# One float32 matmul a block for residual and gate logits, and a reordered tail, in an attention and mixture-of-experts layer

## What was changed

A tile `back_and_gates` holds the identity (128 columns) and the centred gate weights (8 columns) side by side. One ordinary float32 matmul a block of 128 tokens replaces transpose and logits matmul, two blocks in each of two banks; `copy_r` takes each bank's rows and logits out by two copies. In the tail `out_ready` counts tiles and no longer groups, `finish_last(0)` and `last_rstd(0)` stand ahead of group 5's work, `store_last(0)` stands in iteration 6 ahead of `finish_rows`, and the bias matmuls of the second dense batch wait for one `last_step` and no longer for four.

```diff
+        back_and_gates = sb("back_and_gates", [P, C + E], F32)
...
+        residual_at = [t[:, 0:2 * (C + E)].rearrange("p (t c) -> p t c", c=C + E) for t in t_bank]
...
+            pool.tensor_copy(back_and_gates[:, 0:C], ident[:, :])
...
             def send_out(n):
-                pool.wait_ge(out_ready, n + 1)
                 for k in group_tiles(n):
+                    pool.wait_ge(out_ready, k + 1)
                     pool.indirect_dma_start(out, bass.IndirectOffsetOnAxis(xs[:, k, C:ROW].bitcast(U32), 0),
...
             for n in range(GROUPS):
+                if n == 5:
+                    last_rstd(0)
                 second_rstd(n)
                 send_out(n)
-                if n == 5:
-                    last_rstd(0)
...
             def transpose_out():
+
                 for i in range(NT):
-                    t = slice(i * P, (i + 1) * P)
-                    last = pe.transpose(t_bank[0][:, t], rT[:, t], ident[:, :])
+                    last = pe.matmul(residual_at[i // 2][:, i % 2, :], rT[:, i * P:(i + 1) * P], back_and_gates[:, :],
+                                     start=True, stop=True)
                 last.then_inc(yt_psum, 1)
-                for i in range(NT):
-                    last = pe.matmul(logits_at[:, i, :], rT[:, i * P:(i + 1) * P], wg_centred[:, :], start=True, stop=True)
-                last.then_inc(logits_psum, 1)
...
-                    pe.wait_ge(r_copied, d + 1)
+                    pe.wait_ge(r_copied, 2 * d + 1)
                 transposes(0, p % 2, [(0, 3, j) for j in range(4)])
                 if d >= 0 and p == 1:
-                    pe.wait_ge(logits_copied, d + 1)
+                    pe.wait_ge(r_copied, 2 * d + 2)
...
-                    pe.wait_ge(last_step, 4 * last)
+                    pe.wait_ge(last_step, last)
...
             def copy_r(d):
                 dve.wait_ge(yt_psum, d + 1)
-                tiles = t_bank[0][:, :].rearrange("p (t c) -> p t c", c=C)
-                if d in DENSE:
-                    dve.tensor_copy(x1_last[:, DENSE.index(d), :, :], tiles).then_inc(r_copied, 1)
-                else:
-                    if d > 0:
-                        dve.wait_ge(rows_sent, 16 * NT * d)
-                    dve.tensor_copy(x1[:, :, 0:C], tiles).then_inc(r_copied, 1)
-                dve.wait_ge(logits_psum, d + 1)
-                dve.tensor_copy(raw_logits[:, :, :], logits_at).then_inc(logits_copied, 1)
+                rows = x1_last[:, DENSE.index(d), :, :] if d in DENSE else x1
+                if d not in DENSE and d > 0:
+                    dve.wait_ge(rows_sent, 16 * NT * d)
+                for n in range(2):
+                    two = slice(2 * n, 2 * n + 2)
+                    dve.tensor_copy(rows[:, two, 0:C], residual_at[n][:, :, 0:C])
+                    dve.tensor_copy(raw_logits[:, two, :], residual_at[n][:, :, C:C + E]).then_inc(r_copied, 1)
...
             def finish_rows(n):
                 dve.wait_ge(rstd2_ready, n + 1)
                 for k in group_tiles(n):
-                    last = dve.tensor_scalar(out_sb[:, k, :], r2[:, k, :], aggr2[:, k, 0:1], rstd2[:, k:k + 1],
-                                             ALU.subtract, ALU.mult)
-                last.then_inc(out_ready, 1)
+                    dve.tensor_scalar(out_sb[:, k, :], r2[:, k, :], aggr2[:, k, 0:1], rstd2[:, k:k + 1],
+                                      ALU.subtract, ALU.mult).then_inc(out_ready, 1)
...
             for n in range(1, GROUPS + 1):
+                if n == 6:
+                    finish_last(0)
                 second_stats(n - 1)
                 if n == 1:
                     normalise_last(B - 1)
-                if n == 6:
-                    finish_last(0)
...
+                if n == 6:
+                    store_last(0)
                 finish_rows(n - 1)
-                if n == 8:
-                    store_last(0)
```

More of the change, by code:

```diff
@@ L68, in layer @@
         wg_raw = sb("wg_raw", [P, E], F32)
-        wg_centred = sb("wg_centred", [P, E], F32)
+        back_and_gates = sb("back_and_gates", [P, C + E], F32)
         bg_sb = sb("bg_sb", [P, E], F32)
@@ L185, in layer @@
         j_bank = bank[7]
-        logits_at = t_bank[1][:, 0:NT * E].rearrange("p (t e) -> p t e", e=E)
+        residual_at = [t[:, 0:2 * (C + E)].rearrange("p (t c) -> p t c", c=C + E) for t in t_bank]
         counts_at = t_bank[1][:, 0:(NT + 1) * E]
@@ L274, in layer @@
         r_copied = sem("r_copied")
-        logits_psum = sem("logits_psum")
-        logits_copied = sem("logits_copied")
         stats_ready = sem("stats_ready")
@@ L785, in spread @@
                 if j == 0:
-                    pe.wait_ge(r_copied, B)
-                    pe.wait_ge(logits_copied, B)
+                    pe.wait_ge(r_copied, 2 * B)
                 if j >= 2:
@@ L878, in copy_y @@
                 if not (count == 1):
-                    act.wait_ge(logits_psum, count - 1)
+                    act.wait_ge(yt_psum, count - 1)
                 act.activation(rT[:, :], from_bank[:, :], ACT.Copy).then_inc(y_copied, 1)
@@ L1033, in copy_r @@
                 dve.wait_ge(yt_psum, d + 1)
-                tiles = t_bank[0][:, :].rearrange("p (t c) -> p t c", c=C)
-                if d in DENSE:
-                    dve.tensor_copy(x1_last[:, DENSE.index(d), :, :], tiles).then_inc(r_copied, 1)
-                else:
-                    if d > 0:
-                        dve.wait_ge(rows_sent, 16 * NT * d)
-                    dve.tensor_copy(x1[:, :, 0:C], tiles).then_inc(r_copied, 1)
-                dve.wait_ge(logits_psum, d + 1)
-                dve.tensor_copy(raw_logits[:, :, :], logits_at).then_inc(logits_copied, 1)
+                rows = x1_last[:, DENSE.index(d), :, :] if d in DENSE else x1
[5 more added lines that the diff above has]
+                    dve.tensor_copy(raw_logits[:, two, :], residual_at[n][:, :, C:C + E]).then_inc(r_copied, 1)
             def first_stats(d):
                 rows = x1_last[:, DENSE.index(d), :, :] if d in DENSE else x1
-                dve.wait_ge(r_copied, d + 1)
+                dve.wait_ge(r_copied, 2 * d + 2)
                 for i in range(NT):
@@ L1183, in step @@
                     dve.wait_ge(centred_psum, 1)
-                    dve.tensor_copy(wg_centred[:, :], t_bank[1][:, 0:E]).then_inc(centred, 1)
+                    dve.tensor_copy(back_and_gates[:, C:C + E], t_bank[1][:, 0:E]).then_inc(centred, 1)
                 if b > 0:
```

## The computation

```python
x = L0_attn_x                                   # (8, 512, 128), 16 heads of 64, float32
x = _layernorm(x + causal_attention(x) @ w_o)   # softmax over keys, per head
xf = x.reshape(-1, 128)
logits = xf @ Wg + bg                           # 8 experts
idx = argmax(softmax(logits), axis=-1)
h = gelu(einsum('th,ehi->tei', xf, W1) + b1)
y = einsum('tei,eih->teh', h, W2) + b2
out = y[token, idx[token]]                      # each token takes its one expert
x = _layernorm(x + out)
```

## The kernel as it stood

| what | value |
|---|---|
| median of 3 runs | 783.75 us (782.94 to 783.94) |
| profiled execution | 784.79 us, span in the trace 782.9 us |
| TensorE busy | 747.8 us, 96% |
| VectorE busy | 566.8 us, 72% |
| ScalarE busy | 535.7 us, 68% |
| GpSimd busy | 375.8 us, 48% |
| granted TensorE clock, mean | 0.985 |
| chain that ended last | PE 88%, DVE 4%, POOL 3%, issue 2% |

### Its profile

One profiled execution on the slowest core, in us unless ns is written; L12 is line 12 of the kernel. 1 busy time (PEld: TensorE's weight loads), 2 busy tenths in 40 slices (PEclk: granted clock), 3 DMA queues, 4 the chain that ended last, 5 costly groups with the idle time before them and its releaser, 6 DMA issues.

```text
span 782.9 us, 15402 instructions
## 1 busy us (share of the span) xinstructions
PE 747.8 (96%) x5121; PEld 514.4 (66%) x5121; DVE 566.8 (72%) x1972; ACT 535.7 (68%) x1549; POOL 375.8 (48%) x682
## 2 busy tenths in 40 slices
PE   5899999999999999999999999999999999999963
PEld 3566676666666676667666676667666766667652
DVE  3677758887688758875888758875888678838655
ACT  5677757777577757775777757775777678845410
POOL 5477624555254624553454625462455435424664
PEclk9899999999999999999999999999999999999978
DMA  9996000000000000000000000000000352204301
GB/s 303 306 297 191 2 1 1 3 4 12 1 1 1 15 2 1 3 8 8 2 1 1 15 2 1 1 14 1 2 1 8 81 148 49 83 1 116 83 29 34
DMA packets 22654, 35.78 MB, mean 46 GB/s; under 512 B 2457, under 2 KB 13729, under 8 KB 22576
## 3 DMA queue, kind: packets, MB, share of 16 engines
q1 hardware_dynamic: 20816, 31.64, 14.2%
q0 software_dynamic: 1760, 3.17, 1.3%
HBM read 13.94 MB, written 21.31 MB: 45 GB/s over the span
## 4 chain that ended last, share of the span: by engine, by line
PE 88%; DVE 4%; POOL 3%; issue 2%; ACT 1%; DMA 0%; POOLq 0%; SPq 0%; DVEq 0%
PE bank L545 21%; PE bank L552 20%; PE bank L560 19%; PE bank L522 9%; PE bank L524 8%; PE bank L523 8%; POOL out L502 2%; DVE out_sb L1257 1%; PE bank L579 1%; POOL rstd L496 1%; PE bank L778 1%; PE bank L576 1%; DVE bank L1002 1%; PE bank L807 0%; DMA xT<-in_xT 0%
## 5 line engine op out<-in xcount | busy, mean ns | idle before, releaser
L438 POOL TENSOR_SCALAR probs<-probs,rsums 128x512 f32<-128x512 f32 (+3 forms) x512 | 264.3, 531 | 351.0 <-DVE rsums L1008 350.5
L854 ACT ACTIVATE probs<-bank,negmax 128x512 f32<-128x512 f32 (+3 forms) x512 | 266.0, 527 | 65.8 <-DVE negmax L1002 65.3
L1002 DVE CUSTOM_DVE_ANT_0 bank<-bank,mask 128x512 f32<-128x512 f32 (+3 forms) x512 | 243.1, 507 | 88.5 <-PE bank L545 88.4
L552 PE MATMUL bank<-ident,probs 128*128 128x128 f32 x1280 | 179.5, 279 | 1.7 <-POOL probs L438 1.0
L1016 DVE COPY pT<-bank 128x512 f32<-128x512 f32 (+1 forms) x192 | 123.8, 645 | 75.3 <-PE bank L552 75.3
L552 PEld LDWEIGHTS bank<-ident,probs 128*128 128x128 f32 x1280 | 142.2, 141 | 50.3 <-issue 26.0
L560 PE MATMUL bank<-pT,v_sb 128*64 128x512 f32 (+3 forms) x1024 | 152.0, 439 | 0.1
L860 ACT ACTIVATE pT<-bank 128x512 f32<-128x512 f32 (+2 forms) x192 | 94.3, 491 | 75.3 <-PE bank L552 72.3
L560 PEld LDWEIGHTS bank<-pT,v_sb 128*64 128x64 f32 x1024 | 68.1, 137 | 77.2 <-issue 59.2
L545 PE MATMUL bank<-k_hi,q_lo 64*128 64x512 f32 (+3 forms) x512 | 106.4, 412 | 0.8 <-ACT probs L854 0.8
L854 ACT ACTIVATION_READ_ACCUMULATOR probs<-bank,negmax 128x1 f32 x512 | 104.3, 204 | 0.0
(11 more groups left out here) (168 smaller groups left out, 986.1 us busy)
## 6 DMA issues: line engine op xcount, KB each, us to landing
sorted_rows<-fill SPq DMA_DIRECT2D x1, 16770.0 KB, 61.8
w_tile<-in_experts SPq DMA_DIRECT2D x31, 192.5 KB, 2.5
xs<-sorted_rows SPq DMA_DIRECT2D x31, 64.5 KB, 2.0
xT<-in_xT SPq DMA_DIRECT2D x1, 1792.0 KB, 10.3
w_all<-in_experts SPq DMA_DIRECT2D x1, 1540.0 KB, 6.7
wv_raw<-in_wvT SPq DMA_DIRECT2D x1, 512.0 KB, 4.7
wo_raw<-in_wo SPq DMA_DIRECT2D x1, 512.0 KB, 11.4
out<-out_last SPq DMA_DIRECT2D x2, 256.0 KB, 2.3
```

What stands on the lines that cost most here:

```text
L438: pool.tensor_scalar(rows, rows, rsums[:, par, i, h:h + 1], 1.0, ALU.mult, ALU.mult).then_inc(normed, 1)
L552: last = pe.transpose(t_bank[t_no][:, n * P:(n + 1) * P], probs[:, par, h, at:at + P], ident[:, :])
L854: act.activation(probs[:, par, h, rows_of(i)], s_bank[slot][h][:, 0:w], ACT.Exp, scale=-1.0, bias=negmax[:, par, i, h:h + 1], accum_out=su ...
L1002: dve.tensor_tensor_reduce(out=s, in0=s, in1=mask[:, S - w:S], scale=-1.0, scalar=-MASKED, op0=ALU.add, op1=ALU.min, accum_out=negmax[:, p ...
```

## Expected

TensorE was taken to pace attention and GpSimd the tail. From 783.75 us, 2.1 us for attention and 6.4 us for the tail came off, giving 775.25 us; the forecast was 775.2 us, between 773.0 and 778.8 us.

## Measured

Run time went down by 0.95%.

| comparison | before | changed | ratio, 95% interval |
|---|---|---|---|
| first | 783.35 us | 775.99 us (774.49 to 777.15) | 0.9905 [0.9882, 0.9927] |
| again, in a second comparison | 784.52 us | 774.91 us (774.51 to 776.01) | 0.9882 [0.9866, 0.9899] |

The account below looks back on a forecast made before the run.

Parts of the forecast that it names:

- 6.4 us had been forecast: Whole tail: 6.4 us from sends plus 2.0 us minus 1.4 us is 7.0 us, less 0.6 us for longer sends.
- GpSimd and not TensorE paces the tail: Tail: GpSimd sets the pace, repeating reciprocal deviation, wait for the scaled rows and four sends.
- The sends: Tail: GpSimd waiting for a group's first scaled tile alone ends about 0.8 us sooner, 6.4 us over eight groups.
- The order: Tail: earlier bias matmuls remove most of TensorE's 6.50 us wait and GpSimd's 1.98 us wait; 2.0 us won, 1.4 us paid.
- the 1.4 us: GpSimd's path: first dense batch's deviation (1.05 us) ahead of group 5's and four scalings before its rows add some 1.4 us.
- The 0.6 us for longer sends: Tail: estimated deduction of 0.6 us, for sends that now overlap VectorE's scalings and get longer.
- The matmuls in attention: Attention batch ends: four 136-column matmuls take 1.05 us instead of 1.35 us; 0.30 us less, seven times, 2.1 us.
- The way to slower: Attention: non-overlapping passes cost 7.3 us more over seven batches; with half the tail's 7.0 us, 787.5 us; chance of slower 0.03.

## Afterwards

### Why the prediction was right

The forecast was 775.2 us, 8.5 us under 783.75 us; measured were 775.99 us beside 783.35 us (7.4 us less) and, in a second comparison, 774.91 us beside 784.52 us (9.6 us less). Direction and mechanism hold, and so does the size; the terms of the sum fit less well. In the traces the tail gave 7.6 us, where 6.4 us had been forecast, and attention 1.7 us by its own ruler, where 2.1 us had been. That the first comparison ended within 0.8 us of the forecast is partly luck: its trace lost 1.7 us at the start, which no part of the change caused.

**Main cause.** The gain is GpSimd's shorter cycle in the tail. With only the sends waiting by tile the kernel took 779.91 us beside 784.48 us; with only the order changed 782.67 us; with both 777.03 us beside 784.52 us. In the traces the tail, from the last run of value-weighting matmuls to the end, fell from 85.47 to 80.88, 83.54 and 77.61 us, and to 77.84 us with the whole change. Each turn of GpSimd (deviation 1.05 us, wait for the scaled rows, four sends) went from about 7.9 us to 7.13 us, because its wait fell from 1.96 to 1.19 us: it ends with the first tile's scaling, not with the fourth's. Added up over the eight groups, the waits for scaled rows fell from 17.3 to 11.2 us, and the 1.98 us wait for group 6's statistics went; 0.5 us were lost before the first send (below). That makes the 7.6 us of the tail.

**The forecast that GpSimd and not TensorE paces the tail** was right, as long as GpSimd is not made to wait for TensorE. With the changed kernel's bias matmuls held back again until all four steps of the first dense batch were done, TensorE ran at a granted clock of 0.63 from 742.61 to 747.19 us, yet the kernel took 774.02 us beside 784.48 us and the tail 77.36 us. TensorE's 6.50 us wait and its slow matmuls in the kernel before cost only the 1.98 us for which GpSimd waited on group 6.

**The sends: forecast 0.8 us a group, 6.4 us over eight.** Most waits fell by 0.77 us, that of the last group, with three tiles, by 0.51 us; with this edit alone they add up to 11.4 us, 5.9 us less. Of these 4.6 us reached the tail, since the shorter cycle then waited 3.42 us for group 6 instead of 1.98 us; the order freed the rest.

**The order: forecast 2.0 us won and 1.4 us paid, 0.6 us net.** This term was mis-sized. Alone it gave 1.9 us of the tail (1.8 us timed), and on top of the sends by tile 80.88 - 77.61 = 3.3 us. Nothing of the 1.4 us was paid; they had been charged without crediting the place that the work left: the first dense batch's deviation (1.05 us) moved from behind group 5's sends to ahead of them, both on GpSimd, which costs nothing once GpSimd no longer waits there; and its four scalings run on VectorE from 749.14 us, while GpSimd computes group 5's deviation from 749.07 us, so that the step from that deviation to the first send is 2.25 us as in group 4 (749.07 to 751.32 us, 740.92 to 743.17 us).

**The 0.6 us for longer sends** was not needed: the mean send took 1002 ns before and 1003 ns after.

**The matmuls in attention: forecast 0.30 us a batch end, 2.1 us.** Measured were 0.25 us, 1.7 us over seven. The forecast set the length of a row of four 128-column matmuls, 1.05 us, against a distance from start to start, 1.35 us. From start to start those four take 0.99 us (734.48 to 735.47 us), the four of 136 columns take 1.09 us, and why eight more columns cost 0.10 us no run shows. The fused matmul alone took 782.39 us beside 784.48 us. VectorE's extra copies cost no measurable time in attention: the matmuls at a batch end got 0.26 us shorter, and 0.25 us arrived. In the tail VectorE has to wait for all four wide matmuls before its first copy: from the first of them to its statistics are 2.08 us, with the old matmuls and the new tail 1.54 us. So the first send comes 17.13 us after the tail's start instead of 16.58 us. At the third group 0.3 us of that come back, as GpSimd's wait there is 1.20 us and not 1.49 us, and at the end the two tails differ by 0.2 us (77.84 and 77.61 us). Single traces do not settle so little: with the second dense batch's bias matmuls held back, the wide matmuls left a tail of 77.36 us.

**The way to slower, wide matmuls that do not overlap their passes (2.4 us a batch) and half the tail's gain,** did not happen: 1.09 us a batch, and the tail gave more than forecast.

The first comparison came out 2.2 us under the second. Of this 1.2 us lie in the kernel before, whose median was 783.35 us in the one and 784.52 us in the other, and 1.1 us in the changed kernel. In the first trace of the changed kernel the first matmul started at 8.80 us and not at 7.11 us, from a load that landed 0.85 us later and a collision of VectorE and GpSimd; run again, it started at 7.27 us. Whether the other runs of the first comparison started late too is not shown, as only one of them has a trace. In eight traces the first scores start anywhere from 12.41 to 15.67 us, with no order by kernel; a difference of 2 us between single spans is within that. An effect of this size has to be read between marks inside the kernel.

### What to carry to other kernels

Where several engines work in a loop, find the one whose turn is the longest, count what it waits for in one turn, and cut that: a semaphore by tile and not by group took 0.77 us off most turns without touching any work. Two edits of one cycle need not add: the second can be worth more once the first has lengthened the wait that it removes (4.6 and 1.9 us alone, 7.9 us together). When work is only moved along the same engine's queue, charge its new place and credit its old one.
